# Experts: the outputs of a tile behind the first products of the next tile, and eight places for rows and results

### What does this kernel compute?

```python
def _L3_ffn_ref(hidden_states, Wr, br, W1, W2):     # W1: 8 x 256 x 1024, W2: 8 x 1024 x 256
    x = hidden_states.reshape(-1, h)
    route = jax.nn.sigmoid(x @ Wr + br)
    max_prob = jnp.max(route, axis=1, keepdims=True)
    max_ind = jnp.argmax(route, axis=1)
    out = jnp.zeros_like(x)
    for e in range(n_experts):
        mask = (max_ind == e)[:, None].astype(x.dtype)
        y = jax.nn.gelu(x @ W1[e], approximate=False) @ W2[e]
        out = out + mask * y
    out = out * max_prob
    return out.reshape(b, s, h)
...
h = h + _L3_ffn_ref(_layernorm(h, axis=-1), L3_ffn_Wr, L3_ffn_br, L3_ffn_W1, L3_ffn_W2)
```

### What was edited?

TensorE makes the hidden values of tile n, the transposes of tile n+1, and only then the outputs of tile n-1. The rows (`xe`), the results (`ye`) and the token numbers have eight places in place of four. The rows of the first eight tiles are fetched at once; those of a later tile right behind its weights. VectorE copies the transposes of tile n+1, makes the rows of tile n+2 and then the output of tile n-1.

```diff
+ROWS = 8
...
-        "expert": [("xT", 0)] + [x for n in range(NTILE) for x in (("h", n, 0), ("h", n, 1), ("xT", n + 1), ("y", n))
-                                 if x != ("xT", NTILE)],
+        "expert": [("xT", 0)] + [x for n in range(NTILE + 1) for x in (("h", n, 0), ("h", n, 1), ("xT", n + 1), ("y", n - 1))
+                                 if x[1] in range(NTILE)],
...
             def load_rows(n):
-                if n >= RING:
-                    sp.wait_ge(y_sent[n % RING], 16 * (n // RING))
+                if n >= ROWS:
+                    sp.wait_ge(y_sent[n % ROWS], 16 * (n // ROWS))
...
-            for n in range(RING):
+            for n in range(E3):
                 load_rows(n)
             for n in range(RING, NTILE):
                 if n == E3:
                     sp.wait_ge(table_ready, 1)
                 load_weights(n)
-                load_rows(n)
+                if n >= E3:
+                    load_rows(n)
...
             for _ in loop(pe, "expert"):
                 tile_T(0)
-                for n in range(NTILE):
-                    tile(n)
+                for n in range(NTILE + 1):
+                    if n < NTILE:
+                        hidden(n)
+                    if n + 1 < NTILE:
+                        tile_T(n + 1)
+                    if n > 0:
+                        outputs(n - 1)
...
-                for n in range(NTILE):
-                    u = n % RING
+                for n in range(NTILE + 1):
                     if n + 1 < NTILE:
                         tile_T(n + 1)
                     if n + 2 < NTILE:
                         tile_rows(n + 2)
-                    if n >= RING:
-                        v.wait_ge(y_sent[n % RING], 16 * (n // RING))
-                    pb = slots.filled(v, ("y", n))
-                    v.scalar_tensor_tensor(ye[:, u, :], pb[:, 0, 0:D], xe[:, u, D + 2:D + 3], xe[:, u, 0:D],
-                                           ALU.mult, ALU.add).then_inc(y_ready, 1)
-                    v.wait_ge(y_ready, n + 1)
-                    v.sem_inc(slots.free_of(("y", n)), 1)
+                    if n > 0:
+                        tile_out(n - 1)
```

More of the change, by code:

```diff
@@ L395, in tower @@
         r_block = sb("r_block", [1, LATER], I32)
-        e_token = sb("e_token", [P, RING], U32)
+        e_token = sb("e_token", [P, ROWS], U32)
         def view(t, at, *dims, parts=None):
@@ L515, in tower @@
         w_in = [sem(f"w_in{k}") for k in range(RING)]
-        rows_in = [sem(f"rows_in{k}") for k in range(RING)]
+        rows_in = [sem(f"rows_in{k}") for k in range(ROWS)]
         tile_normed = sem("tile_normed")
         y_ready = sem("y_ready")
-        y_sent = [sem(f"y_sent{k}") for k in range(RING)]
+        y_sent = [sem(f"y_sent{k}") for k in range(ROWS)]
         f0_x = view(act, 0, 2, 2, KB, CH)
@@ L582, in tower @@
         r_xT = view(w1, o + 760, KB, CH)
-        xe, e_xn, xeT = view(act, 0, RING, ROW), view(act, 1040, 2, D), view(act, 1552, 2, KB, P)
-        e_h, ye = view(act, 2064, 2, FB3, P), view(act, 4112, RING, D)
+        xe, ye = view(act, 0, ROWS, ROW), view(act, ROWS * ROW, ROWS, D)
+        o = ROWS * (ROW + D)
+        e_xn, xeT, e_h = view(act, o, 2, D), view(act, o + 512, 2, KB, P), view(act, o + 1024, 2, FB3, P)
         def groups(i, first, n=G):
@@ L691, in load_rows @@
                     src = by_block[bass.ds(at, 1), :, :].rearrange("n p d -> (n p) d")
-                sp.dma_start(xe[:, n % RING, :], src).then_inc(rows_in[n % RING], 16)
+                sp.dma_start(xe[:, n % ROWS, :], src).then_inc(rows_in[n % ROWS], 16)
             sp.wait_ge(rstd_ready.sem, rstd_ready.before("attn3"))
@@ L709, in _ @@
                 load_weights(n)
-                load_rows(n)
-            for k in range(RING):
-                sp.wait_ge(y_sent[k], 16 * len(range(k, NTILE, RING)))
+                if n >= E3:
+                    load_rows(n)
+            for k in range(ROWS):
+                sp.wait_ge(y_sent[k], 16 * len(range(k, NTILE, ROWS)))
         @block.gpsimd
@@ L843, in _ @@
                 pool.indirect_dma_start(
[L844 to L848, removed]
+                    out=out, out_offset=bass.IndirectOffsetOnAxis(ap=e_token[:, n % ROWS:n % ROWS + 1], axis=0),
+                    in_=ye[:, n % ROWS, :], in_offset=None, bounds_check=NTOK - 1, oob_is_err=False
+                ).then_inc(y_sent[n % ROWS], 16)
+            for k in range(ROWS):
+                pool.wait_ge(y_sent[k], 16 * len(range(k, NTILE, ROWS)))
         @block.tensor
@@ L1425, in tile_T, with hidden @@
                 done(last, ("xT", n))
-            def tile(n):
+            def hidden(n):
                 u = n % RING
@@ L1438, in tile, with outputs @@
                     done(last, ("h", n, half))
-                if n + 1 < NTILE:
-                    tile_T(n + 1)
+            def outputs(n):
                 pb = slots.take(pe, ("y", n), ("h", n, 0), ("h", n, 1))
                 for fb in range(FB3):
-                    last = pe.matmul(pb[:, 0, 0:D], e_h[:, n % 2, fb, :], ring_w2[u][:, fb, :],
+                    last = pe.matmul(pb[:, 0, 0:D], e_h[:, n % 2, fb, :], ring_w2[n % RING][:, fb, :],
                                      start=(fb == 0), stop=(fb == FB3 - 1))
@@ L2475, in tile_rows @@
             def tile_rows(n):
-                u = n % RING
-                v.wait_ge(rows_in[u], 16 * (n // RING + 1))
+                u = n % ROWS
+                v.wait_ge(rows_in[u], 16 * (n // ROWS + 1))
                 v.tensor_copy(e_token[:, u:u + 1], xe[:, u, D + 3:D + 4])
@@ L2484, in tile_T, with tile_out @@
                 free(v.tensor_copy(xeT[:, n % 2].rearrange("p k t -> p (k t)"), pb[:, 0, 0:D]), ("xT", n))
+            def tile_out(n):
+                u = n % ROWS
+                if n >= ROWS:
+                    v.wait_ge(y_sent[u], 16 * (n // ROWS))
+                pb = slots.filled(v, ("y", n))
+                v.scalar_tensor_tensor(ye[:, u, :], pb[:, 0, 0:D], xe[:, u, D + 2:D + 3], xe[:, u, 0:D],
+                                       ALU.mult, ALU.add).then_inc(y_ready, 1)
+                v.wait_ge(y_ready, n + 1)
+                v.sem_inc(slots.free_of(("y", n)), 1)
             for _ in loop(v, "expert"):
```

### Where does the old version spend its time?

How to read it: one execution, slowest core, us unless ns; L and a number is a source line. 1 busy time by engine, 2 the same in 40 slices (tenths; PEclk the granted TensorE clock), 3 DMA queues, 4 the chain that set the end, 5 groups by cost and what they waited for, 6 DMA issues and landing times.

```text
span 1222.4 us, 22108 instructions
## 1 busy us (share of the span) xinstructions
PE 1094.3 (90%) x9322; PEld 873.9 (71%) x9322; DVE 719.1 (59%) x1481; ACT 418.0 (34%) x693; POOL 198.8 (16%) x171
## 2 busy tenths in 40 slices
PE   6799999898999999999999999699789987499997
PEld 4688866677656588687887877577567665388886
DVE  6778767777766734136354369988687776211110
ACT  3666633663222224031230331111166653111111
POOL 1101112201511100000000023344320022211111
PEclk8999999989999999999999998999899988599999
DMA  8750032000000000000000001000030000477780
GB/s 289 258 180 3 2 121 94 1 1 1 1 1 1 1 1 2 1 1 2 1 3 1 2 1 44 1 1 1 1 139 2 1 15 26 169 263 279 296 298 13
DMA packets 29075, 76.75 MB, mean 63 GB/s; under 512 B 5411, under 2 KB 22116, under 8 KB 23346
## 3 DMA queue, kind: packets, MB, share of 16 engines
q1 hardware_dynamic: 26274, 72.29, 16.5%
q0 software_dynamic: 2704, 3.06, 0.8%
HBM read 57.90 MB, written 18.40 MB: 62 GB/s over the span
## 4 chain that ended last, share of the span: by engine, by line
PE 64%; DVE 24%; ACT 5%; issue 4%; POOL 2%; DMA 1%; DVEq 0%; SPq 0%; POOLq 0%
PE ps L885 11%; PE ps L1368 7%; PE ps L1443 6%; PE ps L875 6%; PE ps L1436 6%; PE ps L1353 4%; PE ps L1203 3%; PE ps L1317 2%; PE ps L1330 2%; DVE work L2027 2%; DVE work L2026 2%; PE ps L991 2%; PE ps L1340 2%; DVE stats L1859 2%; PE ps L945 2%
## 5 line engine op out<-in xcount | busy, mean ns | idle before, releaser
L736 POOL TENSOR_TENSOR var_eps<-moments,c_eps 92x4 f32<-92x4 f32 x31 | 7.9, 256 | 627.3 <-DVE mean L1866 627.1
L1368 PE MATMUL ps<-work,w2a 128*128 128x368 f32 x256 | 80.3, 473 | 3.6 <-issue 3.6
L1368 PEld LDWEIGHTS ps<-work,w2a 128*128 128x128 f32 x256 | 48.3, 190 | 33.6 <-issue 4.2
L1814 ACT ACTIVATE work<-ps 128x512 f32<-128x512 f32 x38 | 22.7, 597 | 143.8 <-PE ps L1436 143.8
L1546 ACT ACTIVATE work<-work 92x736 f32<-92x736 f32 x64 | 52.5, 820 | 18.4 <-DVE work L2027 18.1
L1408 PE MATMUL ps<-wf,work 128*92 128x256 f32 x192 | 48.2, 393 | 9.9 <-DVE h L2418 9.1
L1575 ACT COPY work<-ps 92x736 f32<-92x736 f32 x64 | 46.6, 770 | 28.8 <-PE ps L991 28.5
L991 PE MATMUL ps<-ident,work 92*92 92x92 f32 x512 | 50.4, 252 | 6.7 <-ACT work L1546 5.5
L1875 DVE TENSOR_TENSOR h<-h,ps 92x1024 f32<-92x1024 f32 x20 | 24.3, 1215 | 52.6 <-PE ps L1380 24.2
L991 PEld LDWEIGHTS ps<-ident,work 92*92 92x92 f32 x512 | 43.9, 129 | 15.7 <-ACT work L1546 7.5
L1203 PE MATMUL ps<-xT,wf 128*128 128x368 f32 x144 | 52.1, 506 | 0.0
(11 more groups left out here) (331 smaller groups left out, 2657.2 us busy)
## 6 DMA issues: line engine op xcount, KB each, us to landing
w2a<-in_W SPq DMA_DIRECT2D x18, 1024.0 KB, 7.1
sorted_x<-zrow SPq DMA_DIRECT2D x108, 130.0 KB, 2.5
w<-in_W SPq DMA_DIRECT2D x10, 1024.0 KB, 6.0
wf<-in_W SPq DMA_DIRECT2D x10, 1024.0 KB, 7.2
w2a<-in_w2a SPq DMA_DIRECT2D x1, 4096.0 KB, 12.1
w2a<-in_w SPq DMA_DIRECT2D x2, 1280.0 KB, 5.2
work<-sorted_x SPq DMA_DIRECT2D x19, 130.0 KB, 2.2
wf<-in_wf SPq DMA_DIRECT2D x1, 2316.5 KB
```

What stands on the lines that cost most here:

```text
L1368: last = pe.matmul(pb[:, m, 0:CH], wt[:, j, m * P:(m + 1) * P], a2_uv[:, b, j, :], start=(b == 0 and j == 0), stop=(b == 1 and j == 7))
```

### How fast was the old version?

| | before |
|---|---|
| median of 3 runs | 1225.84 us (1224.37 to 1226.56) |
| the profiled execution | 1224.43 us, its span 1222.4 us |
| TensorE busy over the span | 1094.3 us, 90% |
| VectorE, ScalarE, GpSimd busy | 719.1, 418.0, 198.8 us |
| one tile of the expert stage, from 1071 us to 1207 us of the span | 8.0 us, of which TensorE is busy 7.49 us at a granted clock of 1.00 |
| DMA share in such a tile | 0.75 to 0.86, about 290 GB/s |

### Faster or slower?

The edit cost 1.1% of the run time.

| | before | changed |
|---|---|---|
| median of 4 runs on the same chip | 1225.11 us (1224.25 to 1226.56) | 1239.36 us (1237.62 to 1240.02) |
| ratio, 95% interval | | 1.0113 (1.0100 to 1.0126) |
| the profiled execution, its span | 1224.43 us, 1222.4 us | 1239.77 us, 1238.0 us |

What follows compares the result with a forecast made beforehand. TensorE in the expert stage (19 tiles at 8.0 us) was taken as the bound. Ring +20 us, less 4 and 3.8, with the opening gap set against these: +13, 1239 us; predicted 1238, range 1223 to 1245.

Steps and rivals of the forecast that it cites:

- The range and the direction: Whole kernel: 1238 us, range 1223 to 1245; chances faster 0.17, same 0.05, slower 0.78.
- The length of the ring: Expert stage, tiles 8 to 18: an output waits for rows fetched behind weights, 9.85 us a turn against 8.0.
- The eleven steps together: Expert stage: eleven output-to-output steps held by the wait for rows cost 20 us more than before.
- That the queue is served nearly in order: DMA queue of weights and rows: rows land 0.4 us behind the 2 MB of weights issued ahead of them.
- The rival: DMA queue: small row load overtakes weights, lands within 3 us; ring 6 us, hidden; 1216.6 us; faster given 0.17.
- the size of the removed gap: TensorE before each tile's output products: 0.52 us idle waiting for Gelu; all 19 go, 9.9 us.
- What was to be given back: Expert stage, set against the 20 us: 4 us from eight tiles and 3.8 us from last products, less the opening gap.
- the eight tiles outside the ring: Expert stage, tiles not slowed by the wait for rows: each gains 0.5 us, 4 us together.
- the products done in the wait: TensorE, end of the expert stage: the last products, done during the wait for rows, give back 3.8 us.
- the opening gap: TensorE, first tile: nothing stands between a transposed tile's copy and its products, so about 0.7 us is added.

### Why was the prediction right?

The main cause of the 14.3 us is a ring of waits. In the new order VectorE makes the rows of tile m ahead of the output of tile m-3, and the fetch of those rows starts only when output m-4 is out and queues behind 2 MB of weights. So each output from 5 to 15 waits for a whole fetch that the output before it started; these eleven steps took 110.7 us in place of 88.0. Two small edits show both halves of it: with VectorE's output put ahead of the rows the kernel took 1213.75 us, and with the row load issued just ahead of the weights 1210.74 us, against 1239.36 us for the change as it is. With the eight places but the old order it took 1225.41 us (before in that set of runs: 1224.51), and with the new order but four places and the old row fetches 1264.11 us. The places do not slow the kernel, nor does a lack of weights: with the rows issued first the weights go out 1.1 us later behind their output, and that kernel is the fastest. The ring does.

- **The range and the direction** held: 1238 us was forecast, in a range of 1223 to 1245, and 1239.36 us was measured.
- **The length of the ring** was put at 9.85 us, of 0.75 to the weights' issue, 8.0 until the rows are in, 0.6 for normalising and 0.5 for the output. In one turn read from the trace it was 9.87: 0.74 from the end of the output to the issue, 8.26 until the rows' cast starts, 0.39 until the next output starts, and its 0.48. Over the eleven steps the mean is 10.06. The first took 11.33 us, as its weights went out 1.04 us behind the output and its row load needed 7.8 us; the other ten took 9.94 in the mean. The eleven steps together were forecast to take 20 us more than before and took 22.7 us more.
- **That the queue is served nearly in order** was a reading of one 23 KB load at the kernel's start that took 6.7 us behind large ones. The runs bear it out at the place itself: 130 KB took 6.6 us in the median behind the weights and 2.6 us ahead of them. It agrees with the Trainium skill, page "DMA: Bandwidth & Descriptors", section "Queues, rings and completion order", by which each DMA engine consumes the descriptors of a ring in order.
- **The rival**, that the small load overtakes the weights and the ring stays hidden, was put at 1216.6 us. It fell, since the load did not overtake; but that time for a kernel without the ring was too high as well. The one with VectorE's output first took 1213.75 us and the one with the rows issued first 1210.74 us.
- **The step that was off** is the size of the removed gap. The forecast took off only the 0.52 us in which TensorE stood between the transposes and the output products, for a tile of 7.48 us. The tiles of the changed kernel that are not in the ring take 7.25 us: from the start of the transposes to the start of the outputs it was 0.90 us before (1082.86 to 1083.76) and is 0.22 us now (1085.64 to 1085.86), and the outputs themselves go from 3.53 to 3.46 us until the next products start. So a gap was worth 0.75 us, nearly half as much again as the idle time shows. The timelines of TensorE, before and then changed:

```profile
1082.86 0.38 PE L1424 MATMUL ps<-ident,work 128*128 128x128 f32 x2
1083.76 3.69 PE L1443 MATMUL ps<-w2a,work 128*128 128x256 f32 x16 [0.52 <-issue]
...
1085.64 0.38 PE L1427 MATMUL ps<-ident,work 128*128 128x128 f32 x2
1085.86 3.62 PE L1446 MATMUL ps<-w2a,work 128*128 128x256 f32 x16
```

- **What was to be given back** was put at 4 us for the eight tiles outside the ring and 3.8 us for the products done in the wait, less 0.7 us for the opening gap: 7.1 us. Measured are 7.6 us behind output 15, less the 0.8 us lost up to output 4, so 6.8 us. The parts were off and cancelled by luck. Each of the eight tiles gained 0.75 us and not 0.5, 6 us in all. The products done in the wait gave back about 1.3 us and not 3.8: the step from output 15 to output 16 took 5.94 us, against 7.24 in the kernel with the rows issued first. Of the shortfall 1.5 us is the clock: the output products of tile 16 ran at a granted clock of 0.69 behind the last wait and took 5.15 us in place of 3.62.

### What carries over to other kernels?

When a stage is moved later on one engine, write down for each other engine the order of its waits again, and look for a ring: an output that waits for a fetch that the output before it starts. What counted here was not the bandwidth (the DMA engines were busy 63% of the slow stretch) but the length of that ring, 10.06 us, against the 7.25 us of a tile. A small load that somebody waits for goes ahead of the bulk load that nobody needs yet: here that one swap turned 14 us lost into 14 us gained.

### What did the runs show of the hardware?

The windows of the changed kernel around a wait (start:end and length in us, busy us of TensorE, its weight loads, VectorE, ScalarE and GpSimd, then the granted clock, the DMA share and GB/s):

```profile
1163.20:1165.40 2.20, 0.13 (x3) 0.01 (x1) 0.53 (x3) 0.60 (x1) 0.00 (x0) 1.00 0.20 71
1165.40:1167.40 2.00, 1.90 (x8) 1.55 (x9) 0.76 (x2) 0.00 (x0) 0.87 (x1) 0.93 0.00 0
1167.40:1169.40 2.00, 2.00 (x6) 1.56 (x5) 0.00 (x0) 0.00 (x0) 0.10 (x1) 0.50 0.90 274
```

TensorE had stood for 2.07 us, and the granted clock fell to 0.50, that is 1.2 of 2.4 GHz, about 2 us after it had started again, not while it stood. The sixteen output products in this stretch took 5.38 us in place of 3.69. Inside the ring this was free; behind the last wait it was on the path. Not every wait was followed by such a fall. It came behind waits of 1.93, 2.19, 2.07 and 2.15 us, and did not come behind those of 1.70 and 2.04 us or the shorter ones, nor behind the longest, of 2.87 us, which the timeline of TensorE shows:

```profile
1185.53 0.44 PE L1427 MATMUL ps<-ident,work 128*128 128x128 f32 x2 [2.87 <-DVE work L2487]
1186.07 3.69 PE L1446 MATMUL ps<-wf,work 128*128 128x256 f32 x16
```

What decides it stays open: the length of the wait alone does not.

The scatter of the results, which goes through another queue, landed after 6.2 us in the median when the weights were issued beside it (the kernel before), and after 3.2 us in the kernel that issues the rows first and the weights 1.1 us later. The last four, with no weights in flight, took 2.1 us in the median in both. What makes the difference, the 1.1 us of lead or which packets stand ahead, wasn't tried apart. The Trainium skill, page "DMA: Bandwidth & Descriptors", section "Queues, rings and completion order", says that a completion signal lands only behind every earlier write of its DMA engine, whatever the queue; that would fit these numbers.
